# Causal mask added by a TensorE matmul instead of a VectorE tensor-tensor-reduce, with the softmax reading its scores straight from PSUM

## The chip, the core and the metric

The kernel runs on one core of a Trainium2 chip. TensorE (PE in the profile) multiplies matrices and writes PSUM; VectorE (DVE), ScalarE (ACT) and GpSimd (POOL) work on SBUF, the first two on PSUM too; SyncE (SP) issues the transfers. The metric is the device time of one execution in microseconds (us), the median of the runs: 2185.54 us before, from three runs between 2185.47 and 2185.91.

## The reference

One transformer block over a sequence of S = 1024 rows of D = 512, in float32. There are 32 query heads of 128, 8 key/value heads shared by 4 query heads each, and beside every query head a "latent" head with keys and values of its own. Both branches are causal:

```
def _causal_attn(q, k, v, scale):
    s = jnp.einsum('bhqd,bhkd->bhqk', q, k) * scale
    mask = jnp.tril(jnp.ones((q.shape[2], k.shape[2]), dtype=bool))
    s = jnp.where(mask[None, None], s, jnp.finfo(s.dtype).min)
    p = jax.nn.softmax(s, axis=-1)
    return jnp.einsum('bhqk,bhkd->bhqd', p, v)
...
attn = _causal_attn(q, k, v, SCALE)
lat = _causal_attn(q, lk, lv, SCALE)
return attn @ w_o + lat @ w_lo
```

The block then is x = layernorm(x + attention(x)), followed by x = layernorm(x + ffn(x)), where the ffn picks one of 8 experts by the largest of 8 logits and applies that expert's rank-16 product.

## The kernel before

**Precision.** Each float32 operand of a matmul is held as two parts, `_hi` and `_lo` (the part that remains), and `three` (lines 267 to 272) forms a product from three matmuls of type fp32r: hi by hi, hi by lo, lo by hi. ScalarE makes the hi parts (line 475), VectorE the lo parts (line 637), GpSimd some lo parts of weights (line 611).

**Loops.** An outer loop of 8 passes (GROUPS) holds two pairs written out one after the other (PAIRS), so 16 pairs run. A pair has a projection part ("units", lines 288 to 320), in which queries, keys and values are computed, and an attention part in slots k = 0, 1, 2, .... A pair has 2 heads by 2 branches, 4 steps of 8 tiles, 32 score tiles. Tile n stands for 128 query rows against the keys that a causal mask leaves: `ORDER` = (4, 3, 5, 2, 6, 1, 7, 0) gives the row block i of tile n mod 8, and the tile is 128(i+1) keys wide. The widths of tiles 0 to 7, and of each following eight, are thus 640, 512, 768, 384, 896, 256, 1024, 128.

**One score tile.** It goes through these steps:

- `scores(n)` on TensorE (lines 335 to 347). Even tiles are wide and take PSUM banks 0 and 1, half of the width in each; odd tiles take bank 2. The tile's score banks are therefore used again by tile n+2.
- `row_max(n)` on VectorE (lines 709 to 720): one instruction reads the scores from PSUM, adds the bf16 `mask` (zeros, and -1e30 above the diagonal in the last 128 columns), writes the negated masked scores to SBUF buffer `probs[n % 4]`, and leaves the row's negated maximum in `neg_max`.
- `exponentials(n)` on ScalarE (lines 504 to 508): the exponential in place in `probs`, with the row sum.
- `inverse(n)` on VectorE (line 724), then the scaling of the row in place on GpSimd (line 630).
- `turn_probs(n)` on TensorE, three slots later (lines 349 to 360): 128x128 transposes into PSUM banks 3 to 5, from which ScalarE and VectorE make `pt_hi` and `pt_lo`.
- `with_values` on TensorE (lines 362 to 380): values by transposed probabilities, for two tiles (one chunk) at a time, in slots k with k mod 4 = 1, 2 or 3.

**What sets the order.** Each engine runs an order that is written out by hand, and semaphores hold it. On TensorE slot k is `scores(k)`, a first part of `with_values` in some slots, `turn_probs(k-3)`, then `with_values` in some slots. On ScalarE it is `output_hi`, `probs_hi(k-3)`, `exponentials(k)`. On VectorE it is `probs_lo(k-4)`, `row_max(k)`, `inverse(k-1)`, `output_lo`. Tiles 0 to 2 are computed earlier, inside the last unit of the projection part: `scores(0)`, `scores(1)`, half of the unit, `scores(2)`, the other half.

The waits that the change touches are these. `scores(n)` waits for `maxed` of tile n-2, since that frees its score banks. `row_max(n)` waits for `scored` of tile n and, for the `probs` buffer, for `turned` of tile n-4 (for the first four tiles, for the last transpose of the projection part). `exponentials(n)` waits for `maxed` of tile n.

Of the kernel before, what the change touches and what calls it, by code (L numbers as in the profile page):

```python
# [18 lines left out]
P = 128  # L19
F32 = mybir.dt.float32  # L20
F32R = mybir.dt.float32r
BF16 = mybir.dt.bfloat16
# [4 lines left out]
S, D = 1024, 512  # L27
# [109 lines left out]
def score_banks(n):  # L137
    return (SHORT_BANK,) if n % 2 else LONG_BANKS


def block_kernel(nc, xT, x, wlq, wq, wkv, wlk, wlv, wo, cos, sin, route_a, bwT, out):
    with ExitStack() as ctx:
        def sb(name, shape, dt=F32):
            return ctx.enter_context(nc.sbuf_tensor(name, shape, dt))
# [22 lines left out]
        ident = sb("ident", [P, P])  # L167
        mask = sb("mask", [P, S], BF16)
        neg_max, row_sum, inv_sum = sb("neg_max", [P, 4]), sb("row_sum", [P, 4]), sb("inv_sum", [P, 4])
# [8 lines left out]
        def parts(name):  # L178
# [12 lines left out]
            out_mm out_added ln_chain x1_made x1_turned x1T_made logits_mm route_chain wh_made wh_turned whT_made  # L191
            y_mm y_added ln2_chain ve_made root_made ve2_made root2_made finished stored mask_made scores_seen""".split()
        q = {n: sem(n) for n in names}
# [3 lines left out]
        def per_pair(g, pair, n, k):  # L197

            return g * (PAIRS * n) + (pair * n + k)

        def rope_base(g, pair, k):
            return g * sum(ROPES) + (pair * ROPES[0] + k)
# [63 lines left out]
        def _(pe):  # L266
# [68 lines left out]
            def scores(g, pair, n):  # L335
                i = ORDER[n % ST]
                a, latent = divmod(n // ST, 2)
                if n == 0:
                    pe.wait_ge(q["rope_lo"], rope_base(g, pair, ROPES[pair]))
                keys = (ql_hi[:, 2 + a, :], ql_lo[:, 2 + a, :]) if latent else (k_hi[:], k_lo[:])  # L340
                lhs = [w[:, a, P * i:P * i + P] for w in (ql_hi, ql_lo)]
                w = P * (i + 1) // len(score_banks(n))
                if n >= 2:
                    pe.wait_ge(q["maxed"], per_pair(g, pair, TILES, n - 1))
                for x, bank in enumerate(score_banks(n)):
                    mm = three(ps[:, bank, 0:w], lhs, [t[:, w * x:w * x + w] for t in keys], True, True)
                mm.then_inc(q["scored"], 1)

# [33 lines left out]
            def outputs(g, pair, y, head=False):  # L382
                t = OUT_ORDER[y]
                begun = y < HEADS
                if head:
                    pe.wait_ge(q["maxed"], per_pair(g, pair, TILES, TILES - (y < 2)))
                    pe.wait_ge(q["wo_lo"], SEED + per_pair(g, pair, len(OUT_PARTS), 1))
                    pe.wait_ge(q["o_lo_made"], per_pair(g, pair, CHUNKS, (FIRST_STEP + 1) * ST // 2))
                else:
                    pe.wait_ge(q["o_lo_made"], per_pair(g, pair, CHUNKS, 3 * ST // 2 + y // 2 + 1))  # L390
# [16 lines left out]
            pe.wait_ge(q["lq_lo_made"], 2)  # L407
            pe.wait_ge(q["const_made"], 2)
            with pe.Fori(0, GROUPS) as g:
# [63 lines left out]
        def _(act):  # L473
# [30 lines left out]
            def exponentials(g, pair, n):  # L504
                act.wait_ge(q["maxed"], per_pair(g, pair, TILES, n + 1))
                dst = probs[:, n % P_BUFS, 0:P * (ORDER[n % ST] + 1)]
                nc.scalar.activation(dst, dst, ACT.Exp, bias=neg_max[:, n % 4:n % 4 + 1], scale=-1.0,  # L507
                                     accum_out=row_sum[:, n % 4:n % 4 + 1]).then_inc(q["exped"], 1)
# [78 lines left out]
        def _(pool):  # L587
# [4 lines left out]
            def link(ins):  # L592
                chain[0] += 1
                ins.then_inc(q["const_made"], 1)
                pool.wait_ge(q["const_made"], chain[0])
# [4 lines left out]
                                         pattern=[[-1, P]], channel_multiplier=1))  # L600
            link(nc.gpsimd.memset(mask[:], 0.0))
            nc.gpsimd.affine_select(out=mask[:, S - P:S], in_=mask[:, S - P:S], compare_op=ALU.is_ge, fill=MASKED,
                                    base=0, pattern=[[-1, P]], channel_multiplier=1).then_inc(q["mask_made"], 1)

# [30 lines left out]
        def _(dve):  # L635
# [16 lines left out]
            dve.wait_ge(q["res_in"], 16)  # L652
            dve.wait_ge(q["mask_made"], 1)

# [54 lines left out]
            def row_max(g, pair, n):  # L709
                dve.wait_ge(q["scored"], per_pair(g, pair, TILES, n + 1))  # L710
                if n >= P_BUFS:
                    dve.wait_ge(q["turned"], per_pair(g, pair, T_UNITS, UNITS_BEFORE[n - P_BUFS + 1]))
                else:
                    dve.wait_ge(q["rope_t"], rope_base(g, pair, ROPES[pair]))
                w, b = P * (ORDER[n % ST] + 1), len(score_banks(n))
                dve.sem_inc(q["scores_seen"], 1)
                nc.vector.tensor_tensor_reduce(  # L717
                    out=probs[:, n % P_BUFS, 0:w].rearrange("p (b n) -> p b n", b=b), in0=scores_of(n),
                    in1=mask[:, S - w:S].rearrange("p (b n) -> p b n", b=b), scale=-1.0, scalar=-MASKED,
                    op0=ALU.add, op1=ALU.min, accum_out=neg_max[:, n % 4:n % 4 + 1]).then_inc(q["maxed"], 1)  # L720

# [178 lines left out]
```

## Time and profile before

| | before |
|---|---|
| median of 3 runs | 2185.54 us |
| profiled execution, its own time | 2185.91 us |
| span of the profiled execution | 2184.1 us |
| PE busy | 2102.7 us (96%), 14928 matmuls |
| PE weight loads busy | 1951.9 us (89%) |
| DVE busy | 1404.9 us (64%) |
| ACT busy | 1040.6 us (48%) |
| POOL busy | 886.7 us (41%) |
| granted TensorE clock, mean | 0.992 of full speed |

The busy times of engines overlap, so they don't add up to the span. The 1.8 us between the profiled execution's own time and its span lie around the profiled instructions. Matmuls are pipelined: a row that says 0.28 us for one matmul is its length from start to modelled end, while the distance between the starts of two neighbouring matmuls is what TensorE spends on one. The names in a row stand as moving operand first, stationary operand second: `ps<-k_hi,ql_hi` has keys moving over query weights.

### The profile page before, as it was taken

Reading aid. Unit: us, or ns where it says so; the run is one execution under the profiler, and the core shown is the slowest. Engines: PE = TensorE matmul, PEld = TensorE weight load, DVE = VectorE, ACT = ScalarE, POOL = GpSimd, SP = SyncE. Lnnn points to the kernel's source line nnn. Section 1 sums busy time; section 2 is a strip of 40 time slices with the busy share of each in tenths; the row PEclk is TensorE's granted clock in tenths of the full one; section 3 lists DMA queues with packets and bytes.
Section 4 is the critical chain, followed back from the end, with each engine's and each line's share of the span. In section 5 each row is a group of like instructions: output and inputs, shape, how many; then the busy total and the mean of one; then the engine's idle time right before and its main releaser. Section 6 shows DMA issues by size and latency. Waiting matters only on the chain.

```text
span 2184.1 us, 44663 instructions
## 1 busy us (share of the span) xinstructions
PE 2102.7 (96%) x14928; PEld 1951.9 (89%) x14928; DVE 1404.9 (64%) x3734; ACT 1040.6 (48%) x2501; POOL 886.7 (41%) x769
## 2 busy tenths in 40 slices
PE   6999999999999999999999999999999999999995
PEld 6989999898998989999899998989999898998983
DVE  4656757576575656757567575666756577575765
ACT  2544626355263643726346263553626446263551
POOL 3434434344353434435344353444434344353430
PEclk9999999999999999999999999999999999999997
DMA  4010010100001010010100001010010000100001
GB/s 154 1 32 11 2 53 1 42 1 34 20 1 42 2 42 11 2 42 1 53 1 11 32 2 52 2 32 11 1 53 2 32 11 20 34 1 30 1 11 39
DMA packets 15511, 50.60 MB, mean 23 GB/s; under 512 B 1696, under 2 KB 3744, under 8 KB 15136
## 3 DMA queue, kind: packets, MB, share of 16 engines
q1 hardware_dynamic: 15264, 47.47, 6.4%
q8 instruction: 135, 2.21, 0.4%
q14 instruction: 112, 0.92, 0.1%
HBM read 45.37 MB, written 2.10 MB: 22 GB/s over the span
## 4 chain that ended last, share of the span: by engine, by line
PE 44%; issue 33%; POOL 19%; DVE 2%; POOLq 1%; ACT 0%; DVEq 0%; ACTq 0%
POOL probs L630 13%; PE ps L270 13%; PE ps L271 12%; PE ps L272 12%; PE ps L358 5%; POOL probs L625 4%; POOL pt_lo L611 2%; PE ps L332 1%; DVE pt_lo L637 1%; DVE stats L781 0%; ACT pt_hi L475 0%; PE ps L453 0%; POOLq L629 0%; PE ps L468 0%; POOL wlk_lo L617 0%
## 5 line engine op out<-in xcount | busy, mean ns | idle before, releaser
L630 POOL TENSOR_TENSOR probs<-probs,inv_sum 128x640 f32<-128x640 f32 (+7 forms) x512 | 586.6, 1147 | 691.7 <-DVE inv_sum L724 690.9
L637 DVE TENSOR_TENSOR pt_lo<-ps,pt_hi 128x512 fp32r<-128x512 f32 (+3 forms) x768 | 401.6, 551 | 185.9 <-ACT pt_hi L475 182.7
L507 ACT ACTIVATE probs<-probs,neg_max 128x640 f32<-128x640 f32 (+7 forms) x512 | 397.6, 777 | 165.3 <-DVE neg_max L717 165.3
L475 ACT ACTIVATE pt_hi<-ps 128x512 fp32r<-128x512 f32 (+3 forms) x768 | 347.0, 486 | 168.7 <-PE ps L358 155.2
L717 DVE CUSTOM_DVE_ANT_0 probs<-ps,mask 128x640 f32<-128x640 f32 (+7 forms) x512 | 383.8, 752 | 59.7 <-PE ps L272 43.1
L270 PE MATMUL ps<-pt_hi,x_hi 128*128 128x256 f32 x1280 | 377.7, 295 | 9.4 <-POOL wlk_lo L617 9.4
L272 PE MATMUL ps<-pt_hi,x_lo 128*128 128x256 f32 x1280 | 363.4, 284 | 0.0
L271 PE MATMUL ps<-pt_lo,x_hi 128*128 128x256 f32 x1280 | 362.8, 283 | 0.0
L358 PE MATMUL ps<-ident,probs 128*128 128x128 f32 x2304 | 336.7, 274 | 9.6 <-POOL probs L630 8.0
L358 PEld LDWEIGHTS ps<-ident,probs 128*128 128x128 f32 x2304 | 267.2, 140 | 41.0 <-DVE pt_lo L637 19.6
L270 PEld LDWEIGHTS ps<-pt_hi,x_hi 128*128 128x128 f32 x1280 | 245.7, 192 | 12.3 <-POOL wlk_lo L617 9.8
L625 POOL TENSOR_TENSOR probs<-probs 128x512 f32<-128x512 f32 x192 | 191.7, 1013 | 150.1 <-DVE probs L673 149.6
L611 POOL TENSOR_TENSOR pt_lo<-raw,pt_hi 128x1024 fp32r<-128x1024 f32 x40 | 95.9, 2399 | 377.8 <-ACT pt_hi L475 377.8
L271 PEld LDWEIGHTS ps<-pt_lo,x_hi 128*128 128x128 f32 x1280 | 246.0, 192 | 1.1
L272 PEld LDWEIGHTS ps<-pt_hi,x_lo 128*128 128x128 f32 x1280 | 245.4, 192 | 0.0
L767 DVE TENSOR_TENSOR acc<-ps,acc 128x512 f32<-128x512 f32 x128 | 88.5, 692 | 222.6 <-PE ps L272 222.6
L637 DVE TENSOR_TENSOR ql_lo<-ps,ql_hi 128x512 fp32r<-128x512 f32 (+1 forms) x256 | 140.1, 550 | 131.3 <-ACT ql_hi L475 131.3
L475 ACT ACTIVATE pt_hi<-raw 128x1024 fp32r<-128x1024 f32 (+1 forms) x88 | 78.5, 901 | 270.6 <-PE ps L272 244.6
L270 PE MATMUL ps<-pt_hi,v_hi 128*128 128x256 f32 (+1 forms) x640 | 186.2, 291 | 13.8 <-DVE pt_lo L637 13.8
L475 ACT ACTIVATE ql_hi<-ps 128x512 fp32r<-128x512 f32 (+1 forms) x256 | 124.2, 489 | 154.7 <-PE ps L332 104.2
L270 PE MATMUL ps<-pt_hi,lv_hi 128*128 128x256 f32 (+1 forms) x640 | 185.5, 290 | 9.8 <-DVE pt_lo L637 9.8
L271 PE MATMUL ps<-pt_lo,lv_hi 128*128 128x256 f32 (+1 forms) x640 | 180.1, 281 | 0.0
(110 smaller groups left out, 4654.2 us busy)
## 6 DMA issues: line engine op xcount, KB each, us to landing
raw<-wo SPq DMA_DIRECT2D x32, 512.0 KB, 3.3
raw<-wq SPq DMA_DIRECT2D x16, 512.0 KB, 3.3
raw<-wlv SPq DMA_DIRECT2D x16, 512.0 KB, 4.1
raw<-wkv SPq DMA_DIRECT2D x8, 512.0 KB, 3.5
acc<-xT SPq DMA_DIRECT2D x4, 512.0 KB, 5.9
acc<-x SPq DMA_DIRECT2D x1, 2048.0 KB, 7.8
wlk_raw<-wlk SPq DMA_DIRECT2D x16, 128.0 KB, 3.1
out<-acc SPq DMA_DIRECT2D x8, 256.0 KB, 2.4
```

Of the source, the lines that this page charges most:

```text
L270: pe.matmul(dst, ah, bh, start=first, stop=False, skip_group_check=True)
L271: pe.matmul(dst, ah, bl, start=False, stop=False, skip_group_check=True)
L272: return pe.matmul(dst, al, bh, start=False, stop=last, skip_group_check=True)
L358: mm = pe.transpose(ps[:, T_BANKS[u % len(T_BANKS)], P * (b - b0):P * (b - b0) + P], probs[:, n % P_BUFS, P * b:P * b + P], ident[:])
L475: return nc.scalar.activation(dst, src, ACT.Copy)
L507: nc.scalar.activation(dst, dst, ACT.Exp, bias=neg_max[:, n % 4:n % 4 + 1], scale=-1.0, accum_out=row_sum[:, n % 4:n % 4 + 1]).then_inc(q[ ...
L611: nc.gpsimd.tensor_tensor(l, raw_of(name), h, ALU.subtract).then_inc(q["w_lo_pool"], 1)
L625: nc.gpsimd.tensor_tensor(b[:, 0:n], b[:, 0:n], b[:, 512:512 + n], ALU.add).then_inc(q["rope_add"], 1)
L630: nc.gpsimd.tensor_tensor(b, b, inv_sum[:, k % 4:k % 4 + 1].to_broadcast([P, w]), ALU.mult).then_inc(q["normed"], 1)
L637: return nc.vector.tensor_tensor(dst, src, h, ALU.subtract)
L717: nc.vector.tensor_tensor_reduce(out=probs[:, n % P_BUFS, 0:w].rearrange("p (b n) -> p b n", b=b), in0=scores_of(n), in1=mask[:, S - w:S]. ...
L767: nc.vector.tensor_tensor(acc[:, t, :], ps[:, y % 4, :], acc[:, t, :], ALU.add).then_inc(q["out_added"], 1)
```

## The change

The mask leaves VectorE. GpSimd builds, once, a bf16 identity `ident_b` and a 128x128 bf16 mask block `mask_b`. After the last of a tile's score matmuls TensorE runs one more, with `ident_b` stationary and `mask_b` moving over 128 columns, which adds -1e30 above the diagonal to the last 128 columns of the scores in PSUM. `row_max` becomes a plain maximum over PSUM that writes nothing but `neg_max`. `exponentials` reads the scores from PSUM, no longer from `probs`, and writes `probs`. With that the score banks are held until the exponential has read them, so `scores(n)` now waits for `exped` of tile n-2, and so do the first output products that reuse these banks; the wait for the `probs` buffer moves from `row_max` to `exponentials`.

```diff
@@ tensor: scores
                 if n >= 2:
-                    pe.wait_ge(q["maxed"], per_pair(g, pair, TILES, n - 1))
+                    pe.wait_ge(q["exped"], per_pair(g, pair, TILES, n - 1))
                 for x, bank in enumerate(score_banks(n)):
-                    mm = three(ps[:, bank, 0:w], lhs, [t[:, w * x:w * x + w] for t in keys], True, True)
-                mm.then_inc(q["scored"], 1)
+                    mm = three(ps[:, bank, 0:w], lhs, [t[:, w * x:w * x + w] for t in keys], True)
+
+                pe.matmul(ps[:, bank, w - P:w], ident_b[:], mask_b[:], start=False, stop=True,
+                          skip_group_check=True).then_inc(q["scored"], 1)
@@ tensor: outputs
-                    pe.wait_ge(q["maxed"], per_pair(g, pair, TILES, TILES - (y < 2)))
+                    pe.wait_ge(q["exped"], per_pair(g, pair, TILES, TILES - (y < 2)))
@@ tensor: before the loop
-            pe.wait_ge(q["const_made"], 2)
+            pe.wait_ge(q["const_made"], 6)
@@ scalar: exponentials
                 act.wait_ge(q["maxed"], per_pair(g, pair, TILES, n + 1))
+                if n >= P_BUFS:
+                    act.wait_ge(q["turned"], per_pair(g, pair, T_UNITS, UNITS_BEFORE[n - P_BUFS + 1]))
                 dst = probs[:, n % P_BUFS, 0:P * (ORDER[n % ST] + 1)]
-                nc.scalar.activation(dst, dst, ACT.Exp, bias=neg_max[:, n % 4:n % 4 + 1], scale=-1.0,
+                nc.scalar.activation(dst.rearrange("p (b n) -> p b n", b=len(score_banks(n))), scores_of(n), ACT.Exp,
+                                     bias=neg_max[:, n % 4:n % 4 + 1], scale=1.0,
                                      accum_out=row_sum[:, n % 4:n % 4 + 1]).then_inc(q["exped"], 1)
@@ gpsimd: constants
-            link(nc.gpsimd.memset(mask[:], 0.0))
-            nc.gpsimd.affine_select(out=mask[:, S - P:S], in_=mask[:, S - P:S], compare_op=ALU.is_ge, fill=MASKED,
-                                    base=0, pattern=[[-1, P]], channel_multiplier=1).then_inc(q["mask_made"], 1)
+            link(nc.gpsimd.tensor_copy(ident_b[:], ident[:]))
+            link(nc.gpsimd.memset(mask_b[:], 0.0))
+            link(nc.gpsimd.affine_select(out=mask_b[:], in_=mask_b[:], compare_op=ALU.is_ge, fill=MASKED, base=0,
+                                         pattern=[[-1, P]], channel_multiplier=1))
@@ vector: row_max
                 dve.wait_ge(q["scored"], per_pair(g, pair, TILES, n + 1))
-                if n >= P_BUFS:
-                    dve.wait_ge(q["turned"], per_pair(g, pair, T_UNITS, UNITS_BEFORE[n - P_BUFS + 1]))
-                else:
-                    dve.wait_ge(q["rope_t"], rope_base(g, pair, ROPES[pair]))
-                w, b = P * (ORDER[n % ST] + 1), len(score_banks(n))
-                dve.sem_inc(q["scores_seen"], 1)
-                nc.vector.tensor_tensor_reduce(
-                    out=probs[:, n % P_BUFS, 0:w].rearrange("p (b n) -> p b n", b=b), in0=scores_of(n),
-                    in1=mask[:, S - w:S].rearrange("p (b n) -> p b n", b=b), scale=-1.0, scalar=-MASKED,
-                    op0=ALU.add, op1=ALU.min, accum_out=neg_max[:, n % 4:n % 4 + 1]).then_inc(q["maxed"], 1)
+                nc.vector.tensor_reduce(neg_max[:, n % 4:n % 4 + 1], scores_of(n), AX.XY, ALU.max,
+                                        negate=True).then_inc(q["maxed"], 1)
```

On TensorE, in the attention part, tiles 4 and 5 of the first step stand like this in a row; lines with a minus are of the kernel before, lines with a plus of the changed one, and `[waits ...]` names the semaphore (line 358 before and line 360 after are the transposes).

```order
 L272 MATMUL ps<-k_hi,ql_lo 128x448
-L358 MATMUL ps<-ident,probs 128x128 [waits lv_lo_made,normed]
-L358 MATMUL ps<-ident,probs 128x128 x3
-L344 REGISTER_ALU
-L270 MATMUL ps<-k_hi,ql_hi 128x256 [waits maxed]
+L348 MATMUL ps<-mask_b,ident_b 128x128
+L360 MATMUL ps<-ident,probs 128x128 [waits lv_lo_made,normed]
+L360 MATMUL ps<-ident,probs 128x128 x3
+L344 REGISTER_ALU
+L270 MATMUL ps<-k_hi,ql_hi 128x256 [waits exped]
 L271 MATMUL ps<-k_lo,ql_hi 128x256
 L272 MATMUL ps<-k_hi,ql_lo 128x256
```

The bf16 matmul stands between the last score matmul of a tile and what followed it, and the first score matmul of a tile waits for `exped` where it waited for `maxed`.

On ScalarE, at tiles 3 and 4 of the first step, the kernel before has this in a row (`pt_hi` rows are the hi parts of transposed probabilities):

```order
L475 ACTIVATE pt_hi<-ps 128x128 [waits turned]
L505 REGISTER_ALU
L507 ACTIVATE probs,row_sum<-probs,neg_max 128x384 [waits maxed]
L499 REGISTER_ALU
L475 ACTIVATE pt_hi<-ps 128x4x128 [waits turned]
L505 REGISTER_ALU
L507 ACTIVATE probs,row_sum<-probs,neg_max 128x896 [waits maxed]
```

and the changed kernel has this:

```order
L477 ACTIVATE pt_hi<-ps 128x128 [waits turned]
L507 REGISTER_ALU
L511 ACTIVATE probs,row_sum<-ps,neg_max 128x384 [waits maxed]
L501 REGISTER_ALU
L477 ACTIVATE pt_hi<-ps 128x4x128 [waits turned]
L507 REGISTER_ALU
L511 ACTIVATE probs,row_sum<-ps,neg_max 128x896 [waits turned,maxed]
```

The order on ScalarE is the same; the exponential's source is PSUM, and from tile 4 on it waits for `turned` as well. The exponential of a tile still stands behind the hi parts of tile n-3.

## Rows read from the trace of the kernel before

**Rows 1.** The page: busy us of the engines, share of the span, instructions.

```profile
PE 2102.7 (96%) x14928; PEld 1951.9 (89%) x14928; DVE 1404.9 (64%) x3734; ACT 1040.6 (48%) x2501; POOL 886.7 (41%) x769
```

**Rows 2.** Busy time by stretch, four of 136 us; columns by engine, then granted clock.

```profile
272.00:408.00 136.00, 133.62 (x964) 124.72 (x963) 88.63 (x246) 65.45 (x161) 58.17 (x52) 1.00 0.07 22
```

**Rows 3.** Who waited for whom: us in total, times, longest; of PE.

```profile
PE ps L270 <- DVE pt_lo L637: 28.3, 80, 0.6
```

**Rows 4.** Timeline of PE (start, length): three matmuls of 128 columns, then 256.

```profile
607.47 0.22 PE L270 MATMUL ps<-k_hi,ql_hi 128*128 128x128 f32 x1
607.53 0.28 PE L271 MATMUL ps<-k_lo,ql_hi 128*128 128x128 f32 x1
607.64 0.27 PE L272 MATMUL ps<-k_hi,ql_lo 128*128 128x128 f32 x1
607.75 0.33 PE L270 MATMUL ps<-pt_hi,v_hi 128*128 128x256 f32 x1
607.92 0.28 PE L271 MATMUL ps<-pt_lo,v_hi 128*128 128x256 f32 x1
608.04 0.28 PE L272 MATMUL ps<-pt_hi,v_lo 128*128 128x256 f32 x1
```

**Rows 5.** Timeline of PE: one transpose alone between fp32r matmuls.

```profile
614.72 0.27 PE L358 MATMUL ps<-ident,probs 128*128 128x128 f32 x1
614.89 0.38 PE L270 MATMUL ps<-pt_hi,v_hi 128*128 128x256 f32 x1
615.10 0.28 PE L271 MATMUL ps<-pt_lo,v_hi 128*128 128x256 f32 x1
```

**Rows 6.** Groups by shape, ACT and DVE: busy us, mean ns of one | idle before.

```profile
L475 ACT ACTIVATE ql_hi<-ps 128x512 fp32r<-128x512 f32 x128 | 75.3, 596 | 104.2 <-PE ps L332 104.2
L475 ACT ACTIVATE pt_hi<-raw 128x512 fp32r<-128x512 f32 x32 | 20.2, 630 | 0.0
...
L830 DVE TENSOR_REDUCE top<-route 128x8 f32<-128x64 f32 x1 | 0.2, 221 | 0.0
```

**Rows 7.** Timeline, fifth pair, tiles 2 and 4: scores(n), last row of exponential n-2.

```profile
596.94 0.34 PE L270 MATMUL ps<-k_hi,ql_hi 128*128 128x384 f32 x1
596.97 0.18 ACT L507 ACTIVATION_READ_ACCUMULATOR probs<-probs,neg_max 128x1 f32 x1
...
600.41 0.45 PE L270 MATMUL ps<-k_hi,ql_hi 128*128 128x448 f32 x1
...
600.94 0.19 ACT L507 ACTIVATION_READ_ACCUMULATOR probs<-probs,neg_max 128x1 f32 x1
```

**Rows 8.** Timeline, the same pair, tile 6.

```profile
603.16 0.87 PE L358 MATMUL ps<-ident,probs 128*128 128x128 f32 x6 [0.51 <-POOL probs L630]
603.79 0.48 PE L270 MATMUL ps<-k_hi,ql_hi 128*128 128x512 f32 x1
...
604.53 0.18 ACT L507 ACTIVATION_READ_ACCUMULATOR probs<-probs,neg_max 128x1 f32 x1
...
606.31 0.39 PE L270 MATMUL ps<-pt_hi,v_hi 128*128 128x256 f32 x1 [0.56 <-DVE pt_lo L637]
```

**Rows 9.** Timeline, the same pair, tile 9.

```profile
610.61 0.48 PE L270 MATMUL ps<-ql_hi 128*128 128x512 f32 x1
610.62 0.20 ACT L507 ACTIVATION_READ_ACCUMULATOR probs<-probs,neg_max 128x1 f32 x1
```

**Rows 10.** Timeline, the same pair, tiles 12 to 14.

```profile
618.79 0.45 PE L270 MATMUL ps<-ql_hi 128*128 128x448 f32 x1
620.48 1.09 DVE L717 CUSTOM_DVE_ANT_0 probs<-ps,mask 128x896 f32<-128x896 f32 x1
...
622.19 0.44 PE L270 MATMUL ps<-ql_hi 128*128 128x512 f32 x1
622.57 0.19 ACT L507 ACTIVATION_READ_ACCUMULATOR probs<-probs,neg_max 128x1 f32 x1
...
624.42 0.38 PE L270 MATMUL ps<-pt_hi,lv_hi 128*128 128x256 f32 x1 [0.31 <-DVE pt_lo L637]
```

More of the change, by code:

```diff
@@ L167, in block_kernel @@
         ident = sb("ident", [P, P])
-        mask = sb("mask", [P, S], BF16)
+        ident_b, mask_b = sb("ident_b", [P, P], BF16), sb("mask_b", [P, P], BF16)
         neg_max, row_sum, inv_sum = sb("neg_max", [P, 4]), sb("row_sum", [P, 4]), sb("inv_sum", [P, 4])
@@ L191, in block_kernel @@
             out_mm out_added ln_chain x1_made x1_turned x1T_made logits_mm route_chain wh_made wh_turned whT_made
-            y_mm y_added ln2_chain ve_made root_made ve2_made root2_made finished stored mask_made scores_seen""".split()
+            y_mm y_added ln2_chain ve_made root_made ve2_made root2_made finished stored""".split()
         q = {n: sem(n) for n in names}
@@ L652, in _ @@
             dve.wait_ge(q["res_in"], 16)
-            dve.wait_ge(q["mask_made"], 1)
             def rope(g, pair, r):
```

## The prediction, on record before the changed kernel was run

> **What bounds the kernel now.** I read the page's busy times first: TensorE is busy 96% of the span, VectorE 64%, ScalarE 48%, GpSimd 41% [rows 1]. Then the busy time by stretch, to see whether this share hides slack stages: in each of the four stretches of 136 us that I asked for TensorE is busy 133.3 to 133.6 us at full granted clock (one of the four stands in [rows 2]). So TensorE is the bound in the projection part and in the attention part alike. Then the waits: TensorE stands 28.3 us in 80 waits for `pt_lo` [rows 3], five a pair, and 0.51 us once a pair for GpSimd's scaled row [rows 8], together about 36 us. That is the most that a shorter softmax chain can give back. A faster VectorE by itself gives nothing.
>
> The chain of waits ends in GpSimd and "issue" rows, but it follows what was released last, not what TensorE lacks, so I don't use it. Instead I go through the timeline of one pair, the fifth; the other pairs repeat it to within 0.04 us.
>
> **The change part by part.**
>
> *Work off VectorE.* The maximum over 896 scores takes 1.09 us now [rows 10]. A plain reduce over PSUM is not in the trace. The one reduce there takes 0.221 us for 64 elements in SBUF [rows 6]; with one element a cycle on both, as 896 in 1.09 us has it, 832 more elements end near 1.09 us again. I cost it at no gain, with 0.1 us a tile either way as bounds. VectorE isn't the bound, so it counts only inside the chain scores, maximum, exponential.
>
> *Exponential from PSUM.* No exponential reads PSUM now. Copies on ScalarE of 512 elements take 0.596 us from PSUM and 0.630 us from SBUF [rows 6], so I take 0.03 us less a tile; bounds 0.1 us either way.
>
> *One matmul more per tile.* 32 tiles in 16 pairs give 512 bf16 matmuls of 128 columns, each with a weight load of its own, on the engine that bounds. None like it is in the trace. The nearest are fp32r matmuls of 128 columns [rows 4]. The first costs 0.06 us (607.47 to 607.53), the pure time of its columns; the second and the third cost 0.11 us, since the next weight load is no longer covered, and the 256-column matmul behind them costs 0.17 us where its neighbour costs 0.12. Those three cost 0.33 us together, 0.11 each. The mask matmul stands in that place: a short one, whose successor loads fp32 weights. Upper bound: a lone transpose, another data type between fp32r matmuls, costs 0.17 us itself, and the matmul behind it 0.21 instead of 0.12 [rows 5, 4], 0.26 in all. Lower bound: 0.056. So 29, 56 or 133 us in the sum; I take 0.11, the row that is nearest in shape, which gives 3.52 us a pair.
>
> The Trainium skill, "TensorE: Matmul & The Clock Gate", section "Back-to-back issue gap", gives about 81 ns per matmul for a sustained stream of weight loads and 128-column matmuls; by that the 512 cost 41 us (an estimate from the page). The rows above show 110 ns, for fp32r. Its section on fast weight load says that a 128-column weight load of a type other than FP32 is sped up, which would help the mask's own load but not that of its successor.
>
> *The new wait.* `scores(n)` now needs the exponential of tile n-2 finished, not only its maximum. I compare the start of scores(n) with the end of exponential n-2 in the trace of before, which is the start plus length of its last row; a release takes about 0.05 us more.
> - Tile 2: 597.15 against 596.94, short by 0.21 [rows 7].
> - Tile 4: 601.13 against 600.41, short by 0.72 [rows 7]; this exponential stands behind the hi part of the last projection unit on ScalarE.
> - Tile 6: 604.71 against 603.79, short by 0.92 [rows 8].
> - Tile 9: 610.82 against 610.61, short by 0.21 [rows 9]; tiles 17 and 25 repeat it.
> - Tile 14: 622.76 against 622.19, short by 0.57 [rows 10]; tiles 22 and 30 repeat it.
>
> Elsewhere the exponential is done in time once TensorE is late by the waits above. Queued behind each new wait on TensorE are the transposes of tile n-3 and all that follows, so the loss is whole.
>
> Now the walk, as lateness of TensorE against before, starting at 0 with the scores of tile 0. Each mask matmul between the release and the wait takes 0.11 us off the shortfall.
> - Tile 2: mask 0 also delays the exponential, mask 1 doesn't, so the wait is 0.21 + 0.05 - 0.11 = 0.15. Lateness is 0.22 + 0.15 = 0.37.
> - Tile 4: the exponential of tile 2 is late by 0.48 (0.37 and mask 2) and ends at 601.61. With masks 2 and 3 TensorE is ready at 600.41 + 0.59 = 601.00. It waits 0.65, lateness 1.24.
> - Tile 6: the maximum of tile 4 now starts when its scores are there, 1.0 us later than before, so the exponential ends near 605.71. TensorE's own wait of 0.51 before the transposes of tile 2 is used up by its lateness (1.46 - 0.49 = 0.97). It is ready at 604.76 and waits about 1.0; lateness 1.97. Right after, the wait of 0.56 for `pt_lo` [rows 8] is used up too. At tile 8, with masks 6 and 7, lateness is 1.64.
> - Tile 9: 0.21 + 0.05 - 0.11 = 0.15 of wait.
> - Tile 14: the chain hangs on the scores of tile 12, which start at 618.79 [rows 10]; mask 12 delays both ends, mask 13 only TensorE: 0.57 + 0.05 - 0.11 = 0.51 of wait. Then 0.31 of wait for `pt_lo` falls away [rows 10].
> - So eight tiles add 0.88 for masks, 0.15 and 0.51 for waits, less 0.31: 1.23 us. Two more steps do the same.
>
> At the end of the pair lateness is 1.64 + 3 x 1.23 = 5.3 us, of which masks are 3.5 and waits 1.8 net. Over 16 pairs it is 85 us. The exponential that is shorter by 0.03 us shortens each wait, about 0.25 us a pair, 4 us in all. The profiled execution took 2185.91 us, so 2185.9 + 85 - 4 = 2267; against the median, 0.4 us lower, 2266 us.
>
> *The rest.* VectorE no longer waits for the `probs` buffer; ScalarE does, but behind the hi parts of tile n-3, which need later transposes, so this costs nothing. The first output products wait for exponentials that ended two slots earlier. GpSimd's constants are done long before TensorE's first unit, and the 128x1024 memset goes.
>
> **The rivals.**
> - *Cheap mask.* The mask matmul costs only its columns, 0.056 us. Less relief makes each wait longer by 0.05: 0.45 + 0.20 + 0.56 - 0.31 = 0.90 us per eight tiles, 1.4 to tile 8, 4.1 a pair, 66 us; less 4 is 2248 us. For it: the first of the three rows [rows 4], and bf16 is narrower. Against it: the two rows after. The Trainium skill's 81 ns (page and section above) would lie between, by estimate near 2256 us.
> - *Waits covered.* The mask costs 0.11 but the new wait nothing net, because the chain gets shorter by more than I allow: 2186 + 56 = 2242 us; with the cheap mask 2215. Against it: shortfalls of 0.57 to 0.92 us against at most 0.2 of gain in maximum and exponential.
> - *Dear mask.* Switching type costs as round a lone transpose, 0.26 us [rows 5]: 8.3 us a pair in masks, waits mostly swallowed (0.85 us at tile 6, 0.36 at tile 14), 8.8 a pair, 2185.5 + 140 = 2326 us.
> - *Not slower.* The shorter chain removes all of TensorE's 36 us of waits, the new wait never binds, and the masks cost only 29 us in columns: 2185.5 - 36 + 29 = 2179 us. It decides for faster from the point where a mask costs less than 0.07 us and exponential n-2 ends ahead of scores(n) everywhere. Five places of every pair speak against it.
>
> **How the numbers follow.** I give the forecast 0.50, the cheap mask 0.22, waits covered 0.14, dear mask 0.11, not slower 0.03. The predicted time is 2266 us. The range reaches down past the cheap mask with both operations 0.1 us shorter (about 2230) and up to a mask of 0.18 us with both slightly longer (near 2305); what is left out is the far ends of dear mask, of covered waits with a cheap mask, and the last case. A measurement of this kernel can tell a change of 0.2% (4.4 us) from none. Slower by more than that holds in all cases but the last: 0.96; the last I split, 0.02 faster, and 0.02 within 0.2%.
>
> **What would show it right or wrong.** The matmul of line 348 should appear 512 times, with about 0.11 us between starts that before had none. In the waits, PE for `probs` of the exponential's line should appear some 140 times, with about 0.65 and 1.0 us at tiles 4 and 6 and 0.5 us at tiles 14, 22 and 30, near 60 us in all. PE waits for `pt_lo` should fall from 28.3 us to about 5 (the one a pair at its end), and the wait for GpSimd's row should be gone. The reduce should take within 0.1 us of the old maximum at each width, the exponential 0.03 us less. The projection part should be unchanged in length. Wrong would be a mask matmul outside 0.05 to 0.15 us, waits for the exponential under 30 us, or a loss outside the attention part.

## The result, and the profile of the changed kernel

The changed kernel takes 2227.72 us, the median of four runs (2226.05 to 2228.73), against 2185.67 us before: 1.0190 times as long, with a 95% interval of 1.0177 to 1.0202, so 42 us more. The forecast was 2266 us with a range of 2230 to 2305 us. The direction was right, the size was not: half of the loss forecast came, and the time lies 2 us below the range.

The page of the changed kernel (busy us, share of the span, instructions) answers to [rows 1]:

```profile
span 2225.0 us, 45112 instructions
...
PE 2146.3 (96%) x15440; PEld 1945.0 (87%) x15440; DVE 1399.8 (63%) x3222; ACT 1031.9 (46%) x2501; POOL 886.6 (40%) x770
```

TensorE has the 512 matmuls more and is as full as before. VectorE lost only 5 us: what left is the row that read the accumulator, most of which lay inside the maximum's own time, and the maximum itself costs the same. The groups by shape (count, busy us, mean ns of one, idle before) show it, beside the exponential and the mask matmul; the first three lines are of the kernel before, the others of the changed one:

```profile
L717 DVE CUSTOM_DVE_ANT_0 probs<-ps,mask 128x896 f32<-128x896 f32 x64 | 69.7, 1089 | 0.1
L717 DVE DVE_READ_ACCUMULATOR2_ANT neg_max<- 128x1 f32 x512 | 42.5, 83 | 0.0
L507 ACT ACTIVATE probs<-probs,neg_max 128x896 f32<-128x896 f32 x64 | 67.0, 1047 | 23.3 <-DVE neg_max L717 23.3
```

```profile
L348 PE MATMUL ps<-mask_b,ident_b 128*128 128x128 bf16 x512 | 117.9, 230 | 0.0
L716 DVE TENSOR_REDUCE neg_max<-ps 128x1 f32<-128x896 f32 x64 | 69.4, 1084 | 3.9 <-PE ps L348 3.9
L511 ACT ACTIVATE probs<-ps,neg_max 128x896 f32<-128x896 f32 x64 | 64.5, 1009 | 6.8
```

The maximum over 896 takes 1.08 us, where one took 1.09 in [rows 10]. The exponential over 896 takes 1.01 us, 0.04 less than the 1.05 of the kernel before. The waits (us in total, times, longest) answer to [rows 3]:

```profile
PE ps L270 <- ACT probs L511: 27.4, 80, 0.8
...
PE ps L270 <- DVE pt_lo L643: 4.7, 16, 0.3
PE ps L360 <- POOL probs L636: 3.0, 16, 0.2
```

TensorE waits for the exponential 80 times, five times a pair: ahead of the scores of tiles 4, 6, 14, 22 and 30. The waits ahead of tiles 9, 17 and 25 are too short for these rows; they show only in the distances between starts, as described below. Of its 80 waits for `pt_lo` only the 16 at the end of each pair are left.

In what follows *lateness* is again how much later TensorE starts the scores of a tile than before, both counted from the scores of tile 0 of the same pair, as a mean over the 16 pairs. In the changed kernel it is 0.24 us at tile 2, 1.19 at tile 4, 1.69 at tile 6, 0.97 at tile 7, and then grows by 0.5 us in each eight tiles to 2.46 at tile 31. The pairs take 2.6 us more each, 16 x 2.6 = 42 us, so all of the loss lies in the attention part, spread evenly over the pairs.

This is the changed kernel's timeline at tile 6 of the fifth pair, TensorE and ScalarE (start, length, what; in brackets the idle time shown):

```profile
613.75 0.82 PE L360 MATMUL ps<-ident,probs 128*128 128x128 f32 x6
615.10 0.19 ACT L511 ACTIVATION_READ_ACCUMULATOR probs<-ps,neg_max 128x1 f32 x1
615.35 0.50 PE L270 MATMUL ps<-k_hi,ql_hi 128*128 128x512 f32 x1 [0.78 <-ACT probs L511]
...
616.61 0.40 PE L272 MATMUL ps<-k_hi,ql_lo 128*128 128x512 f32 x1
616.85 0.23 PE L348 MATMUL ps<-mask_b,ident_b 128*128 128x128 bf16 x1
616.91 0.50 PE L360 MATMUL ps<-ident,probs 128*128 128x128 f32 x3
617.16 0.36 PE L270 MATMUL ps<-pt_hi,v_hi 128*128 128x256 f32 x1
```

The last row of exponential 4 ends at 615.29 and scores(6) start at 615.35. The values product, which had waited with 0.56 us shown in [rows 8], now follows the three transposes with no wait at all. The mask matmul takes 0.06 us of TensorE here, from 616.85 to 616.91.

### The profile page after: what moved, and what is told of

Read it like the earlier page. It is cut to its first block, busy times and chain, and to the rows that moved or that the text cites. A ratio compares the mean times of both kernels' runs of the same rounds, so it can differ in the third digit from the quotient of the medians.

```text
span 2225.0 us, 45112 instructions
## 1 busy us (share of the span) xinstructions
PE 2146.3 (96%) x15440; PEld 1945.0 (87%) x15440; DVE 1399.8 (63%) x3222; ACT 1031.9 (46%) x2501; POOL 886.6 (40%) x770
## 4 chain that ended last, share of the span: by engine, by line
issue 60%; POOL 36%; PE 2%; DVE 1%; POOLq 1%; ACT 0%; DVEq 0%; ACTq 0%
POOL probs L636 26%; POOL probs L631 7%; POOL pt_lo L617 3%; POOLq L635 1%; POOL wlk_lo L623 1%; DVE stats L778 0%; PE ps L270 0%; PE ps L271 0%; PE ps L272 0%; PE ps L455 0%; PE ps L470 0%; PE ps L447 0%; POOLq L630 0%; DVE acc L803 0%; DVE acc L841 0%
## 5 line engine op out<-in xcount | busy, mean ns | idle before, releaser
L716 DVE TENSOR_REDUCE neg_max<-ps 128x1 f32<-128x640 f32 (+7 forms) x512 | 383.3, 751 | 89.1 <-PE ps L348 89.0
L511 ACT ACTIVATE probs<-ps,neg_max 128x640 f32<-128x640 f32 (+7 forms) x512 | 381.7, 746 | 119.2 <-DVE neg_max L716 112.5
L360 PEld LDWEIGHTS ps<-ident,probs 128*128 128x128 f32 x2304 | 246.9, 141 | 10.4 <-DVE pt_lo L643 9.8
```

The lines of the kernel that those rows point to most:

```text
L360: mm = pe.transpose(ps[:, T_BANKS[u % len(T_BANKS)], P * (b - b0):P * (b - b0) + P], probs[:, n % P_BUFS, P * b:P * b + P], ident[:])
L511: nc.scalar.activation(dst.rearrange("p (b n) -> p b n", b=len(score_banks(n))), scores_of(n), ACT.Exp, bias=neg_max[:, n % 4:n % 4 + 1], ...
L716: nc.vector.tensor_reduce(neg_max[:, n % 4:n % 4 + 1], scores_of(n), AX.XY, ALU.max, negate=True).then_inc(q["maxed"], 1)
```

## The experiments

Times are medians of 4 runs, of 10 in experiments 6 and 7. Ratios are to the kernel before, with their 95% interval.

**1. The mask matmul alone.** Added to the kernel before:

```diff
-                    mm = three(ps[:, bank, 0:w], lhs, [t[:, w * x:w * x + w] for t in keys], True, True)
-                mm.then_inc(q["scored"], 1)
+                    mm = three(ps[:, bank, 0:w], lhs, [t[:, w * x:w * x + w] for t in keys], True)
+
+                pe.matmul(ps[:, bank, w - P:w], ident_b[:], mask_b[:], start=False, stop=True,
+                          skip_group_check=True).then_inc(q["scored"], 1)
```

> The kernel before plus the bf16 mask matmul behind each tile's scores; the maximum, the exponential and the waits stay as before (the mask is thus added twice, which leaves the probabilities as they are). Theory A, from the trace of the changed kernel: one mask matmul takes 0.04 us from TensorE ahead of an fp32r matmul and 0.07 us ahead of a transpose, 0.063 on average, 2.0 us a pair, of which some 0.44 us falls into waits that TensorE had anyway. So +1.6 us a pair, +25 us, near 2211 us. Rival B, the 0.11 us of the prediction: 3.5 us a pair less 0.7, +45 us, near 2231 us.

Measured 2208.13 us, 1.0108 (1.0091 to 1.0125): +22.5 us. The 0.11 us of the prediction falls. The total came near the +25 us of theory A, but partly by luck. Counted from the starts, the masks cost 2.5 us a pair and not 2.0, and 1.2 us of that, not 0.44, went where TensorE had been idle. Its waits show the second part:

```profile
PE ps L271 <- DVE pt_lo L644: 20.0, 80, 0.5
```

That was 28.3 us before [rows 3].

**2. The new wait alone.** The kernel before, with

```diff
-                    pe.wait_ge(q["maxed"], per_pair(g, pair, TILES, n - 1))
+                    pe.wait_ge(q["exped"], per_pair(g, pair, TILES, n - 1))
```

and the same in `outputs`.

> The kernel before with scores(n) and the first output products waiting for the exponential of tile n-2 where they waited for its maximum; no mask matmul, maximum and exponential as before. Theory A: the waits that TensorE had before are longer than the idle time shown for them, since that is counted from the modelled end of the last matmul (0.53 us instead of 0.31 at tiles 14, 22, 30; 0.78 instead of 0.56 at tile 6; 0.66 instead of 0.51 ahead of it), and lateness uses them up in full: lateness 1.7 us at tile 6, 0.9 after it, then 0.26 + 0.62 - 0.53 = 0.35 us each eight tiles, 1.9 us a pair, +31 us, near 2217 us. Rival B, with the shown idle times as in the prediction: 1.1 us and 0.57 us each eight tiles, 2.8 us a pair, +45 us, near 2231 us.

Measured 2217.86 us, 1.0147 (1.0130 to 1.0164): +32 us, as theory A has it. Step by step too: lateness was 0.26 at tile 2, 1.14 at tile 4, 1.78 at tile 6, 1.00 at tile 7; then +0.27 at tile 9 and +0.62 at tile 14, and 0.52 given back right behind. The waits of TensorE:

```profile
PE ps L270 <- ACT probs L507: 47.3, 80, 1.1
...
PE ps L358 <- POOL probs L630: 6.0, 16, 0.4
PE ps L270 <- DVE pt_lo L637: 4.7, 16, 0.3
```

One thing was not in the expectation: at tiles 11, 19 and 27 lateness fell by 0.15 us. Ahead of each stands the lone transpose of [rows 5]. Its 0.17 us to the next matmul held a wait of 0.14 us that the rows show as no wait at all. In the changed kernel the same place reads:

```profile
625.97 0.23 PE L348 MATMUL ps<-mask_b,ident_b 128*128 128x128 bf16 x1
626.04 0.28 PE L360 MATMUL ps<-ident,probs 128*128 128x128 f32 x1
626.07 0.36 PE L270 MATMUL ps<-pt_hi,v_hi 128*128 128x256 f32 x1
```

There the transpose takes 0.03 us to the start of the next.

**3. Without the mask matmul.** The changed kernel less its `pe.matmul` of line 348.

> The changed kernel without the mask matmul (the causal mask inside the diagonal blocks is left out). Theory A, 0.063 us a mask matmul, of which 5 of 8 tell by tile 8 and 6 of 8 in each eight tiles after it (the others fall between a release and a wait): 23 matmuls x 0.063 = 1.45 us a pair, 23 us under the changed kernel, near 2204 us. Rival B, 0.11 us each: 40 us under it, near 2188 us.

Measured 2202.47 us, 1.0079 (1.0062 to 1.0096): 25 us under the changed kernel. This kernel leaves the causal mask inside the diagonal blocks out. That again fits the smaller price. Experiments 1 and 3 take the matmul in and out of two different kernels and find 22.5 and 25 us.

This kernel and that of experiment 2 both wait for the exponential and have no mask matmul; they differ by the maximum and the exponential, old against new. The new ones are 15 us faster, 2202.47 against 2217.86 us. From scores(4) to the end of its exponential are 3.77 us instead of 3.97, and from scores(12) 3.82 instead of 3.97, so the waits at tiles 6, 14, 22 and 30 are shorter; another 0.2 us a pair comes from a shorter wait for GpSimd at the end of the pair. A shorter chain on VectorE and ScalarE is worth nothing while TensorE doesn't wait for it, and is worth this once it does.

**4. The mask matmul in fp32r.** Identity and mask block held as fp32r instead of bf16 (the mask block is built in a float32 tile and copied):

```diff
-        ident_b, mask_b = sb("ident_b", [P, P], BF16), sb("mask_b", [P, P], BF16)
+        ident_b, mask_b = sb("ident_b", [P, P], F32R), sb("mask_b", [P, P], F32R)
```

> The changed kernel with the identity and the mask block held as fp32r instead of bf16, so that the mask matmul is of the type of its neighbours. Theory A: the 0.11 us of three fp32r matmuls of 128 columns is the price of their own fp32 weight loads, which the bf16 identity doesn't have: 0.11 us each now, +0.047 us x 23 a pair, +17 us over the changed kernel, near 2245 us. Rival B: the type of the short matmul doesn't matter (its load is hidden behind the matmul ahead, and only its successor's load shows): no change, near 2228 us.

Measured 2225.68 us, 1.0187 (1.0170 to 1.0204), the same as with bf16. My theory A fell: bf16 is not why the matmul is cheap. In its timeline the fp32r mask matmul takes 0.06 us ahead of transposes, where the bf16 one takes 0.07:

```profile
630.45 0.22 PE L349 MATMUL ps<-mask_b,ident_b 128*128 128x128 f32 x1
630.51 0.60 PE L361 MATMUL ps<-ident,probs 128*128 128x128 f32 x4
630.87 0.36 PE L271 MATMUL ps<-ql_hi 128*128 128x256 f32 x1
```

The type does show in the weight loads of the mask matmul, first the changed kernel, then this one:

```profile
L348 PEld LDWEIGHTS ps<-mask_b,ident_b 128*128 128x128 bf16 x512 | 49.3, 96 | 78.4 <-issue 68.9
L349 PEld LDWEIGHTS ps<-mask_b,ident_b 128*128 128x128 f32 x512 | 96.6, 189 | 6.7
```

The fp32r load takes twice as long, 189 ns instead of 96, and the kernel's time doesn't change: in the median the fp32r load starts together with the matmul ahead of it and is over 0.02 us after the mask matmul's start.

**5. The mask matmul inside the scores.** In the changed kernel the price of the mask matmul goes by what follows it. Ahead of transposes it takes 0.07 us and the transposes behind it cost hardly more than before. Ahead of an fp32r matmul it takes 0.04 us itself, but the matmul behind it takes 0.20 to 0.21 instead of 0.12:

```profile
628.11 0.23 PE L348 MATMUL ps<-mask_b,ident_b 128*128 128x128 bf16 x1
628.14 0.36 PE L270 MATMUL ps<-pt_hi,v_hi 128*128 128x256 f32 x1
628.35 0.28 PE L271 MATMUL ps<-pt_lo,v_hi 128*128 128x256 f32 x1
628.46 0.28 PE L272 MATMUL ps<-pt_hi,v_lo 128*128 128x256 f32 x1
```

So it costs 0.12 us there. Only behind scores of 128 columns it adds 0.08, since there the fp32r matmul that follows took 0.17 us without it too [rows 4]. The test puts the mask matmul where its successor is always an fp32r matmul:

```diff
-                    mm = three(ps[:, bank, 0:w], lhs, [t[:, w * x:w * x + w] for t in keys], True)
-
-                pe.matmul(ps[:, bank, w - P:w], ident_b[:], mask_b[:], start=False, stop=True,
-                          skip_group_check=True).then_inc(q["scored"], 1)
+                    part = ps[:, bank, 0:w]
+                    ks = [t[:, w * x:w * x + w] for t in keys]
+                    inside = bank == score_banks(n)[-1]
+                    pe.matmul(part, lhs[0], ks[0], start=True, stop=False, skip_group_check=True)
+                    pe.matmul(part, lhs[0], ks[1], start=False, stop=False, skip_group_check=True)
+                    if inside:
+                        pe.matmul(ps[:, bank, w - P:w], ident_b[:], mask_b[:], start=False, stop=False,
+                                  skip_group_check=True)
+                    mm = pe.matmul(part, lhs[1], ks[0], start=False, stop=inside, skip_group_check=True)
+                mm.then_inc(q["scored"], 1)
```

> The changed kernel with the mask matmul put ahead of the tile's last score matmul instead of behind it, so that its successor is always an fp32r matmul, never a transpose. Theory S (the successor sets the price: 0.12 us ahead of an fp32r matmul, 0.07 us ahead of a transpose, as the trace of the changed kernel has it): 22 of 32 mask matmuls a pair get dearer by 0.05 us and the 3 ahead of a lone transpose by 0.2, about 1.5 us a pair, of which three quarters tell, +18 us, near 2245 us. Rival M (a mask matmul costs its own columns wherever it stands): no change, 2227 us.

Measured 2237.74 us, 1.0234 (1.0217 to 1.0251): 10 us over the changed kernel. Theory S holds in direction, M falls; the size was 18 us forecast. One part of that was wrong, the 0.2 us at the lone transposes, which were three hidden waits and no price (experiment 2). At tiles 14, 22 and 30 lateness grew by the same 0.39 to 0.41 us as in the changed kernel, since there the wait for the exponential takes up the dearer matmul. Its timeline has the 0.29 us where a 448-column matmul usually takes 0.20:

```profile
616.52 0.23 PE L352 MATMUL ps<-mask_b,ident_b 128*128 128x128 bf16 x1
616.55 0.45 PE L354 MATMUL ps<-k_hi,ql_lo 128*128 128x448 f32 x1
616.84 0.60 PE L366 MATMUL ps<-ident,probs 128*128 128x128 f32 x4
```

**6 and 7. How long is a wait?** Four, then six idle matmuls of 256 columns went ahead of four waits for `pt_lo` a pair in the kernel before. The edit changes a second thing: at every values product the wait for `pt_lo` now stands behind the other waits.

```diff
-                    pe.wait_ge(q["pt_lo_made"], per_pair(g, pair, T_UNITS, UNITS_BEFORE[n + 1]))
                     if m == 0:
                         pe.wait_ge(q["lv_lo_made"], per_pair(g, pair, 4, 4))
                     if m >= len(O_BANKS):
                         pe.wait_ge(q["o_lo_made"], per_pair(g, pair, CHUNKS, m - len(O_BANKS) + 1))
+                    if n in (2, 10, 18, 26):
+                        for _ in range(4):
+                            pe.matmul(ps[:, O_BANKS[m % len(O_BANKS)], 256 * (m % 2):256 * (m % 2) + 256], k_hi[:, 0:P],
+                                      k_hi[:, 0:256], start=True, stop=True, skip_group_check=True)
+                    pe.wait_ge(q["pt_lo_made"], per_pair(g, pair, T_UNITS, UNITS_BEFORE[n + 1]))
```

> The kernel before with four idle fp32r matmuls of 256 columns (0.12 us each, 0.48 in all) ahead of the wait for pt_lo in front of the first values product of tiles 2, 10, 18 and 26, the four places a pair where TensorE waits for pt_lo in slots 6, 14, 22, 30. Theory P (a wait is the distance between the starts less the time of the matmuls in it): the waits are 0.80 us in slot 6 and 0.54 us in the others, so the four cost nothing, 2186 us. Rival I (a wait is the idle time that the row shows, 0.56 and 0.31 us): 3 x 0.17 us a pair show, +8 us, 2194 us.

Measured 2179.90 us, 0.9973 (0.9963 to 0.9982).

> The same with six matmuls, 0.72 us. Theory P: 3 x 0.18 us a pair show, +9 us, 2195 us. Rival I: 3 x 0.41 + 0.16 us a pair show, +22 us, 2208 us.

Measured 2186.56 us, 1.0004 (0.9994 to 1.0013).

Rival I wanted +8 and +22 us. The four matmuls even came out 6 us faster. The timeline of the one with four shows the first part of it, at tile 14:

```profile
622.63 0.49 PE L358 MATMUL ps<-ident,probs 128*128 128x128 f32 x3
622.87 0.72 PE L374 MATMUL ps<-k_hi 128*128 128x256 f32 x4
623.43 0.30 PE L270 MATMUL ps<-pt_hi,lv_hi 128*128 128x256 f32 x1
623.57 0.28 PE L271 MATMUL ps<-pt_lo,lv_hi 128*128 128x256 f32 x1
```

From the transposes to the values product are 0.80 us, and in the kernel before they are 0.80 us too:

```profile
623.62 0.49 PE L358 MATMUL ps<-ident,probs 128*128 128x128 f32 x3
```

to 624.42 in [rows 10], of which the transposes take 0.25. The wait is thus some 0.55 us, where the row shows 0.31. The first values matmul behind it takes 0.14 us here and took 0.22 (624.42 to 624.64) in the kernel before; behind six idle matmuls it takes 0.12. At tile 6, where the fill didn't reach the end of the wait, it takes 0.22 us as before. By lateness that is 0.07 us at each of tiles 14, 22 and 30, some 3.5 us over 16 pairs.

The rest comes from places where no idle matmul stands. At tiles 10, 18 and 26 the lone transpose takes 0.17 us to the next start in the kernel before [rows 5], and in this kernel:

```profile
613.81 0.27 PE L358 MATMUL ps<-ident,probs 128*128 128x128 f32 x1
613.89 0.39 PE L270 MATMUL ps<-pt_hi,v_hi 128*128 128x256 f32 x1
```

That is 0.08 us less, and only the order of the waits has changed there. Counted from the end of the last `pt_lo` row, the product starts after 0.13 us in the kernel before and after 0.05 us here. So 0.08 of the 0.14 us of each hidden wait comes from the wait for `o_lo` that stood behind the one for `pt_lo`, and the move gives back another 3 x 16 x 0.07 = 3.5 us. The end of the pair takes 1 us of the two parts back. In the kernel before, the products of tiles 14, 22 and 30 start 0.13 us after `pt_lo` too, so the runs don't tell whether the quicker first matmul there comes from the idle matmuls or from the moved wait.

With six matmuls the stretch is 1.04 us, 0.24 longer, of which 0.10 comes back in the first values matmul, and the lone transposes give back the same 0.07 each. Lateness is 0.25 us at tile 31 and 0.08 at the end of the pair, which is the +1 us. Rival I falls even with the moved wait allowed for at all six places, 8 us in all: with six matmuls it would have +14 us. The waits are as long as the starts show, with 0.08 us of most of them due to the second wait.

**8. Values behind the scores.** If these waits are real time, work can be put into them. The kernel before, with the whole values product of tiles 2, 6, 10, ... put behind the scores of the next slot:

```diff
-    PV_AFTER[_k] = (_n, 0, _cut)
-    PV_BEFORE[_k + 1] = (_n, _cut, _blocks)
+    PV_BEFORE[_k + 1] = (_n, 0, _blocks)
```

> The kernel before with the whole values product of tiles 2, 6, 10, ... put behind the scores of the next slot, where its first half stood ahead of them. Theory P: in slots 6, 14, 22 and 30 the scores of 128 columns (0.28 us) now fill part of TensorE's wait for pt_lo of 0.54 to 0.80 us, 1.1 us a pair, so 18 us faster, near 2168 us. Rival: the softmax chain (GpSimd's scaling) then makes TensorE wait elsewhere and half of it comes back, near 2177 us.

Measured 2162.65 us, 0.9893 (0.9876 to 0.9910): 23 us faster than the kernel before and 65 us faster than the changed one. That is 5 us more than theory P had, and not all from the places that it named. By lateness the four places give 0.32 and 3 x 0.35 = 1.37 us a pair, where the theory had 1.1: beside the 0.28 us of the scores, the 256-column matmul that stood behind them now takes 0.12 us instead of 0.17 [rows 4]. The first values matmul behind the wait still takes 0.22. Another 3 x 0.14 us a pair come at the lone transposes, whose hidden waits the move fills too. And 0.3 us are lost to a new wait for GpSimd at the end of the pair, as the rival had it, though smaller. At tile 14 the scores of 128 columns now stand inside the wait:

```profile
617.52 0.49 PE L357 MATMUL ps<-ident,probs 128*128 128x128 f32 x3
617.77 0.31 PE L269 MATMUL ps<-ql_hi 128*128 128x128 f32 x1
...
618.31 0.38 PE L269 MATMUL ps<-pt_hi,lv_hi 128*128 128x256 f32 x1
```

From the transposes to the values product are 0.79 us, as before. TensorE's waits for `pt_lo` are down to 32:

```profile
PE ps L357 <- POOL probs L629: 14.3, 32, 0.5
...
PE ps L269 <- DVE pt_lo L636: 9.1, 32, 0.3
```

**9. The same move in the changed kernel.**

> The changed kernel with the same move. Theory P: lateness has used up these waits already, so there is nothing to fill: 2227 us, within 3 us of the changed kernel. Rival (the gain is from the order itself and not from the wait): 10 us or more faster here as well.

Measured 2228.42 us, 1.0194 (1.0177 to 1.0211), as the changed kernel. The same edit that is worth 23 us before is worth nothing after, because lateness has used up what it would fill. This is the plainest sign of where more than half of the missing loss went.

**10. An increment in front of the maximum.** The changed kernel, with

```diff
+                dve.sem_inc(q["scores_seen"], 1)
                 nc.vector.tensor_reduce(neg_max[:, n % 4:n % 4 + 1], scores_of(n), AX.XY, ALU.max,
```

> The changed kernel with a semaphore increment of VectorE between the wait for the scores and the maximum, as the kernel before has it. Between the start of scores(12) and the start of its maximum lie 1.70 us before and 1.61 us in the changed kernel, although the mask matmul (0.07 us) stands between, so the maximum starts about 0.15 us quicker after its release. Theory A: that increment is the 0.15 us; the waits for the exponential at tiles 6, 14, 22 and 30 grow by it, +10 us, near 2237 us, and the 1.61 becomes 1.76. Rival B: it is the old instruction itself that starts slower; no change, 2227 us, 1.61 us.

Measured 2233.80 us, 1.0216 (1.0199 to 1.0233), 6 us over the changed kernel. The two intervals just overlap, but the trace is plain, first the changed kernel, then this one, at tile 4:

```profile
611.47 0.47 PE L270 MATMUL ps<-k_hi,ql_hi 128*128 128x448 f32 x1 [0.42 <-ACT probs L511]
613.07 1.09 DVE L716 TENSOR_REDUCE neg_max<-ps 128x1 f32<-128x896 f32 x1 [0.25 <-PE ps L348]
```

```profile
613.05 0.47 PE L270 MATMUL ps<-k_hi,ql_hi 128*128 128x448 f32 x1 [0.42 <-ACT probs L511]
614.76 1.09 DVE L717 TENSOR_REDUCE neg_max<-ps 128x1 f32<-128x896 f32 x1 [0.36 <-PE ps L348]
```

From the scores to the maximum are 1.71 us instead of 1.60. From scores(12) it is 1.68 us instead of 1.61; there the changed kernel's maximum starts right behind a `pt_lo` row of VectorE and gains less. Lateness grows by 0.58 instead of 0.50 us per eight tiles, and tile 31 is at 2.83 instead of 2.46. The increment is thus 0.11 us at tile 4 and 0.07 at tile 12: theory A holds for about half of what it claimed. The rest may lie in the old instruction (rival B) or in the second wait that stood ahead of it; which of them was not tried.

## Why the prediction was wrong

**What bounds the kernel.** Right: TensorE bounds before and after, and taking work from VectorE gave nothing by itself. But the "about 36 us" of waits on TensorE was the step that carried the error furthest. It was read from the idle times shown. TensorE's idle time is counted from the modelled end of the last matmul, which lies 0.16 us (256 columns) to 0.25 us (a transpose) behind the point where the next could have started. Read as the distance between starts less the time of the matmuls in it, the five waits of [rows 8, 10] are 0.66, 0.80 and 3 x 0.55 us a pair, and three waits of 0.14 us at the lone transposes are shown as nothing. That is 3.5 us a pair, 56 us in all. My walk let lateness use up 2.0 us of it, and in the runs it used up 3.4. This term alone is 1.4 x 16 = 22 us of the 38 us by which the forecast was too high. Experiment 2 shows it used up with the new wait alone, and experiments 6, 7 and 9 show from the other side that the waits are that long: idle matmuls and scores fit into them.

**The mask matmul** was mis-sized: 0.11 us forecast, 2.5 us a pair measured from starts (22 ahead of transposes at 0.07, 6 ahead of fp32r matmuls at 0.12, 4 behind 128-column scores at 0.08), 0.08 us each on average. That is 16 us of the error. The failing step is "the mask matmul stands in that place": the rows taken [rows 4] had fp32r successors, and the order has transposes behind 22 of the 32. The explanation I then had, the narrow type, fell in experiment 4; experiment 5 shows that the successor sets it. The dear-mask rival rested on the lone transpose [rows 5], and that was a hidden wait, no price. The Trainium skill, "TensorE: Matmul & The Clock Gate", section "Back-to-back issue gap", gives about 81 ns for one matmul of 128 columns in a sustained stream with weight loads. The mean of 0.08 us here agrees, but the trace decides, since by successor it is 0.07 or 0.12. Its section "Weight-path perf modes — Fast Weight Load (FWL) and DoubleRow" says that the load of 128 weights is sped up when their type is not FP32. The trace of experiment 4 bears that out for the load itself, 96 against 189 ns, but the kernel's time shows no difference, 2227.72 against 2225.68 us.

**The new wait** came at the places forecast, and nearly in size. Less the masks ahead of them, and with the old wait added that was used up ahead of tile 6, the growth of lateness gives these waits:

| tile | forecast | measured |
|---|---|---|
| 2 | 0.15 | 0.0 |
| 4 | 0.65 | 0.67 |
| 6 | 1.0 | 0.98 |
| 9, 17, 25 | 0.15 each | 0.16 each |
| 14, 22, 30 | 0.51 each | 0.34 each |

That tile 6 came out as forecast is luck. The old wait of 0.66 us that lateness used up ahead of it was taken at 0.49, which makes the wait longer by 0.17, and the chain from scores(4) was some 0.2 us shorter than before with its maximum starting on release, where the forecast allowed 0.03.

At tile 14 the chain was 0.14 us shorter, 3.83 us from scores(12) to the end of its exponential instead of 3.97: the exponential gave 0.04, where I had taken 0.03 off, and the quicker start of the maximum 0.09, which I didn't have at all (experiment 10). That is 6 us of the error. The three terms give 44 us, and the gap is 38. Some 0.3 us a pair came on top: the first score matmul of tile 2 takes 0.26 us instead of 0.18, the wait for GpSimd at the end of the pair grows by 0.09, and the rest is a few hundredths at several tiles that were not traced to a cause.

**The maximum and the exponential from PSUM** were sized right as rows: no gain in the one, 0.03 to 0.04 us in the other. What they are worth was not: 4 us in the forecast, and 15 us between experiments 2 and 3, the larger part of the shorter chain by the quicker start of the maximum. The wait moved to ScalarE cost nothing, and the projection part did not change.

**The signs that I had named.** The text called waits for the exponential under 30 us a sign against it, and the profile shows 27.4. By the same misreading this was the wrong yardstick: from the starts they are 3.1 us a pair, 50 us. The 140 waits that I named were nine a pair, as in my list. Of these the rows show five; the three of 0.16 us at tiles 9, 17 and 25 show only in the starts, and the one at tile 2 was not there.

**The rivals.** "Waits covered" (2242 us) was nearest in time, but it named another way: the new wait binds eight times a pair, and what pays for it are TensorE's old waits. The cheap mask came next (2248 us); its 0.056 us is as far below the measured 0.08 as my 0.11 is above it. Both effects together, which neither rival had, is what happened. "Not slower" stayed far off, although its mechanism, that TensorE's old waits pay, was part of the truth.

The sum, in us a pair: masks +2.5, waits for the exponential +3.1, tile 2, end of pair and small differences +0.3, old waits used up -3.4, together 2.5, where 2.6 were measured. Over 16 pairs 94 us of new cost met 54 us of old waiting.

## What to carry to other kernels

On TensorE, read a wait and a price from the distance between starts, not from the idle time or the length of a row; and before a new cost is charged in full, add up the waits that the engine has already, for they pay first. A short matmul is priced by what follows it, so look up its place in the order. Here 0.08 us a tile more on the engine that bounds cost 22 us by itself, and taking that work from an engine with a third of its time free gave nothing where TensorE didn't wait for it.

## What was new about the hardware

- The first fp32r matmul of 256 columns behind a wait took 0.22 us, its neighbours 0.12; behind four and six idle matmuls put inside the wait it took 0.14 and 0.12. Behind transposes without a wait it took 0.20, but there the last transpose took 0.03 us to the next start instead of 0.11, so nothing is lost.
- With the wait for `pt_lo`, which ends last, ahead of the wait for `o_lo` on TensorE, the values product started 0.13 us after the last `pt_lo` row; with it behind, 0.05 us after (lone transposes, kernel before against experiments 6 and 7). At tile 6, where the other wait is for `lv_lo`, it was 0.05 us either way; why is open.
- A 128-column matmul with a weight load of its own cost 0.07 us ahead of transposes and 0.12 us ahead of an fp32r matmul in bf16, and 0.06 and 0.11 in fp32r, although its weight load took 96 ns in bf16 and 189 ns in fp32r. Behind scores of 128 columns it added 0.08 in bf16 and 0.11 in fp32r.
- A semaphore increment between VectorE's wait and its instruction delayed the instruction by 0.11 us, and by 0.07 us where VectorE was still busy with the work ahead.
